# Four phases of an image model: local attention as one stream, new queues and buffers for its loads, wider rings in the width transforms, one copy moved in global attention

## What was changed

- Local attention has no loops left: 512 steps for each phase are written out as one stream over all heads. The score matmuls are three steps ahead across heads too.
- The first head comes in two parts (the first 1024 tokens of the queries, some more of the keys, under a semaphore of their own), the mask in three, and a window's last chunk for each patch of the first four heads is loaded from ScalarE's queue, which also brings identity and mask. Waits for windows are eight instead of four for each group.
- The last chunk's transposes and value matmuls use its real number of keys, so windows and probabilities are no longer zeroed; the head's result is stored in two parts.
- Width transforms: rings of four buffers instead of two, stores on ScalarE's queue.
- Global attention: the copy of the maxima's rows goes from ScalarE (step 12) to VectorE (step 9); VectorE does its subtraction between its two maxima instead of after both; a head's result is stored in four parts.
- At each phase's end the semaphores are cleared by five engines in turn instead of one.

```diff
-        for sem in self.used:
-            self.nc.sync.sem_clear(sem)
+        nc = self.nc
+        engines = (nc.sync, nc.scalar, nc.vector, nc.tensor, nc.gpsimd)
+        for k, sem in enumerate(self.used):
+            engines[k % len(engines)].sem_clear(sem)
...
-    COL_STEP, ROW_STEP, COPY_STEP = 7, 8, 12
+    COL_STEP, ROW_STEP, COPY_STEP = 7, 8, 9
...
-                sp.wait_ge(block_out, QB * (n + 1) + FREE)
-                sp.dma_start(out[b * S:(b + 1) * S, h * hd:(h + 1) * hd].rearrange("(t p) f -> p t f", p=P),
-                             o_head[u][:, :, :]).then_inc(head_stored[u], 16)
+                img = out[b * S:(b + 1) * S, h * hd:(h + 1) * hd].rearrange("(t p) f -> p t f", p=P)
+                for part in range(STORES):
+                    tiles = slice(part * S // P // STORES, (part + 1) * S // P // STORES)
+                    sp.wait_ge(block_out, QB * n + (part + 1) * QB // STORES + FREE)
+                    sp.dma_start(img[:, tiles, :], o_head[u][:, tiles, :]).then_inc(head_stored[u], 16)
...
-            def rows_to_q(mj, u, q0):
-                act.wait_ge(rows_ready, mj + 1)
-                act.activation(q_hm[u][hd:P, bass.ds(q0, GT)], row_ps[hd:P, :], ACT.Copy).then_inc(q_ready, 1)
-
-            def attend(j, u_next, q_next):
+            for kp in range(LEAD):
+                whole(0, kp)
+                high(kp)
+            whole(0, LEAD)
+            for j in blocks_of(act):
                 for kp in range(LEAD, KP + LEAD):
                     high(kp)
-                    if kp == COPY_STEP:
-                        rows_to_q(j + 1, u_next, q_next)
...
+            def rows_to_q(mj, u, q0):
+                dve.wait_ge(rows_ready, mj + 1)
+                dve.tensor_copy(q_hm[u][hd:P, bass.ds(q0, GT)], row_ps[hd:P, :]).then_inc(q_ready, 1)
...
-                    for x in range(2):
-                        reduce_half((j + n) * UNITS, k, x)
+                    reduce_half((j + n) * UNITS, k, 0)
                     if kp + 1 < KP:
                         low(j, kp + 1)
                     else:
                         low(j + 1, 0)
+                    reduce_half((j + n) * UNITS, k, 1)
+                    if kp == COPY_STEP:
+                        rows_to_q(j + 1, u_next, q_next)
...
-    PARTS = 4
-    assert PARTS == HG
+    PARTS = 8
+    STEPS = B * heads // 2 * N
+    ASIDE = 3
+    EARLY_TOKENS = 2 * PR * W
+    EARLY_ROWS = min(H, 2 * PR + k // 2 + 1)
     TWO = 2
+    STORES = 2
...
+        def load_window(eng, b, x, t, ch):
+
+            img = v[b * S:(b + 1) * S, x * HG * vw:(x + 1) * HG * vw].rearrange("(r c) f -> r c f", c=W)
+            _, _, r0, c0 = patch_origin(t, k)
+            n, a = rows_of(ch), r0 + cr * ch
+            eng.dma_start(vwin[x][0:n * wc, t * NC + ch, :],
+                          img[a:a + n, c0:c0 + wc, :]).then_inc(v_loaded[x][t * PARTS // PATCHES], 16)
+
+        def load_mask(eng, vr):
+            eng.dma_start(mask[:, 3 * vr:3 * vr + 3, :],
+                          masks[3 * vr:3 * vr + 3].rearrange("v p n -> p v n").bitcast(BF16)).then_inc(mask_in[vr], 16)
...
+            def load_head(n, u, first_q=0, last_q=S, first_k=0, last_k=S, done=None):
+                done = done or head_loaded[u]
...
+            load_head(0, 0, 0, EARLY_TOKENS, 0, EARLY_ROWS * W, first_loaded)
+            load_first(range(4))
+            load_head(0, 0, EARLY_TOKENS, S, EARLY_ROWS * W, S)
+            load_first(range(4, PATCHES // 2))
             load_head(1, 1)
-            for part in range(2, PARTS):
...
-        def bodies(eng):
-
-
-            with eng.Fori(0, B) as b:
-                for x in range(NHG):
-                    with eng.Fori(0, PAIRS) as a:
-                        yield b * (NHG * PAIRS) + x * PAIRS + a, b, x, a
...
-            for n in range(3):
-                scores(0, n)
-            for pair, b, x, a in bodies(pe):
-                for s in range(N + 2):
-                    if s + 3 < N:
-                        scores(pair, s + 3)
-                    elif s < N:
-                        scores(pair + 1, s + 3 - N)
-                    if s < N:
-                        turn(pair, s)
-                    if s >= 2:
-                        values(pair, s - 2, b, x, a)
+            for s in range(3):
+                scores(s)
+            for s in range(STEPS + 2):
+                if s + 3 < STEPS:
+                    scores(s + 3)
+                if s < STEPS:
+                    turn(s)
+                if s >= 2:
+                    values(s - 2)
...
+            act.dma_start(idt[:, :], ident).then_inc(consts_in, 16)
+            for t in range(ASIDE):
+                load_window(act, 0, 0, t, NC - 1)
+                load_mask(act, t)
...
-            for pair, b, x, a in bodies(act):
-                for s in range(N + 3):
-                    if s < N:
-                        act.wait_ge(bias_ready, pair * N + s + 1)
-                        act.activation(p32[s % SB][:, 0:keys], sc[s % SB][:, 0:keys], ACT.Exp,
-                                       bias=bias[:, s % SB:s % SB + 1], scale=exp_scale).then_inc(exp_done, 1)
-                    if 1 <= s <= N:
-                        m = s - 1
-                        act.wait_ge(pt_ready, pair * N + m + 1)
-                        act.activation(p_hi[m % SB][0:ck, :], pt[m % 2][0:ck, 0:NC * P], ACT.Copy).then_inc(hi_ready, 1)
-                    if s >= 6 and s % 4 == 2:
-                        quad = s // 4 - 1
-                        act.wait_ge(pv_done, pair * QUADS + quad + 1)
-                        sums = ov[quad % 2][:, 0:4 * vw].rearrange("p (t f) -> p t f", f=vw)
-                        act.activation(o_low[quad % 2][:, :, :], sums[:, :, hd + 1:vw], ACT.Copy).then_inc(low_copied, 1)
+            for s in range(STEPS + 4):
+                if s < STEPS:
+                    act.wait_ge(bias_ready, s + 1)
+                    act.activation(p32[s % SB][:, 0:keys], sc[s % SB][:, 0:keys], ACT.Exp,
+                                   bias=bias[:, s % SB:s % SB + 1], scale=exp_scale).then_inc(exp_done, 1)
+                if s + ASIDE < PATCHES:
+                    load_window(act, 0, 0, s + ASIDE, NC - 1)
...
-                dve.memset(vwin[x][:, NC - 1:PATCHES * NC:NC, :], 0.0).then_inc(v_zeroed, 1)
-            for x in range(SB):
-                dve.memset(p32[x][:, :], 0.0).then_inc(consts, 1)
-            dve.wait_ge(consts, CONSTS)
-
-            def maxima(pair, n):
-                dve.wait_ge(sc_ready, pair * N + n + 1)
-                dve.tensor_reduce(neg_max[:, n % SB:n % SB + 1], sc[n % SB][:, 0:keys], AX.X, ALU.max,
+
+            for x in range(2):
+                dve.memset(pt[x][:, (NC - 1) * P:NC * P], 0.0).then_inc(consts, 1)
...
+    RING = 4
...
-        pr = [ph.ps(f"p{k}", [P, 512]) for k in range(4)]
+        x_in = [ph.sb(f"x{u}", [P, FEW, C]) for u in range(RING)]
+        r_in = [ph.sb(f"r{u}", [P, FEW, C]) for u in range(RING)]
+        y = [ph.sb(f"y{u}", [P, FEW, C]) for u in range(RING)]
+        pr = [ph.ps(f"p{k}", [P, 512]) for k in range(2 * RING)]
...
+            load(0, 0)
+            sp.dma_start(m[:, :], matrix).then_inc(m_loaded, 16)
+            for u in range(1, RING):
+                load(0, u)
+            with sp.Fori(0, STEPS // RING - 1) as i:
+                for u in range(RING):
+                    sp.wait_ge(copied, 2 * (RING * i + u) + 2)
+                    load(i + 1, u)
+
+        @block.scalar
+        def _(act):
             def store(i, u):
-                sp.wait_ge(copied, 2 * (2 * i + u) + 2)
+                act.wait_ge(copied, 2 * (RING * i + u) + 2)
                 if inverse:
                     for b in range(B):
-                        sp.dma_start(lines(out, i, u, b), y[u][b * W:(b + 1) * W, :, :]).then_inc(stored[u], 16)
+                        act.dma_start(lines(out, i, u, b), y[u][b * W:(b + 1) * W, :, :]).then_inc(stored[u], 16)
                 else:
-                    sp.dma_start(packed(out, i, u), y[u][:, :, :]).then_inc(stored[u], 16)
-
-            sp.dma_start(m[:, :], matrix).then_inc(m_loaded, 16)
-            for u in range(2):
-                load(0, u)
-            with sp.Fori(0, STEPS // 2 - 1) as i:
-                for u in range(2):
+                    act.dma_start(packed(out, i, u), y[u][:, :, :]).then_inc(stored[u], 16)
+
+            with act.Fori(0, STEPS // RING) as i:
+                for u in range(RING):
                     store(i, u)
```

More of the change, by code:

```diff
@@ L484, in global_attention_phase @@
     HEADS = B * heads
+    STORES = 4
     STAT = 256.0
@@ L725, in attend @@
                                ACT.Copy).then_inc(sums_out, 1)
[L727 to L732, removed]
-                for u in range(2):
-                    with act.Fori(0, QB - 1) as qb:
-                        attend(a * (2 * QB) + u * QB + qb, u, (qb + 1) * GT)
-                    attend(a * (2 * QB) + u * QB + QB - 1, 1 - u, 0)
         @block.vector
```

(121 more changed lines are left out.)

110 lines of the change are left out of this document (52 added, 58 removed).

## What the kernel has to compute

```python
# layers 0 and 2: attention over a 7x7 (layer 0) or 3x3 (layer 2) window, 8 heads of 32
attn = softmax(einsum('bnijd,bijkd->bijk', q, k_nb))      # k_nb: the window's keys
out  = einsum('bnijk,bnijkd->bnijd', attn, v_nb)
# layer 1: spectral filter
xf = rfft2(x, axes=(1, 2)); x = irfft2(softshrink(mlp(xf))) + x
# layer 3: global attention, 4 heads of 64 over all 4096 pixels
atten = softmax(einsum('bihd,bjhd->bijh', q, k) * scale, axis=2)
res   = einsum('bijh,bjhd->bihd', atten, v)
```

## Where the time went without the edit

| what | before |
|---|---|
| time, median of 3 runs | 5574.29 us (5573.16 to 5577.85) |
| the profiled execution's own time | 5586.52 us |
| its span | 5584.7 us |
| PE / DVE / ACT / POOL busy | 84% / 70% / 68% / 44% |
| DMA, mean over the span | 78 GB/s |
| steps of local attention, layer 0 / layer 2, from - to | 256 - 826 us / 2067 - 2507 us |
| width transforms, matmuls from - to | 1314 - 1391 us / 1653 - 1758 us |
| global attention, from - to | 3145 - 5471 us |

### Profiler output for the unedited kernel

The page is one execution under the profiler, slowest core; times in us unless marked ns, Lnnn a source line. Parts: engine busy times, 40 slices in busy tenths (PEclk is TensorE's granted clock), DMA queues, the critical chain, the costliest instruction groups (busy, mean ns, idle before and its releaser), DMA issues. The chain is left out here.

```text
span 5584.7 us, 145469 instructions
## 1 busy us (share of the span) xinstructions
PE 4677.5 (84%) x49125; PEld 3030.6 (54%) x49125; DVE 3887.4 (70%) x7259; ACT 3819.2 (68%) x5887; POOL 2429.7 (44%) x3046
## 2 busy tenths in 40 slices
PE   6669888996764657887967699999999999999997
PEld 4356665663531435665644355555555555555555
DVE  5569886663113547883436688888888888888883
ACT  5469884441222758885725399888989899989893
POOL 4322223330001433333316366666666666666664
PEclk9789998997676878998978799999999999999999
DMA  4455542114336345652226600101010101010105
GB/s 139 144 115 127 116 90 66 56 57 131 80 88 172 125 129 124 140 108 86 84 86 220 177 0 13 26 7 32 1 38 1 39 1 38 1 39 1 38 1 192
DMA packets 561336, 436.68 MB, mean 78 GB/s; under 512 B 225947, under 2 KB 541469, under 8 KB 548893
## 3 DMA queue, kind: packets, MB, share of 16 engines
q1 hardware_dynamic: 561053, 432.94, 29.9%
HBM read 273.11 MB, written 159.74 MB: 78 GB/s over the span
## 5 line engine op out<-in xcount | busy, mean ns | idle before, releaser
L594 POOL TENSOR_TENSOR ga_p_lo<-ga_p,ga_p_hi 128x512 f16<-128x512 f32 x1281 | 1462.5, 1158 | 877.1 <-DVE ga_p_lo L764 822.2
L749 DVE TENSOR_REDUCE ga_part_max<-ga_mx 128x1 f32<-128x512 f32 x2096 | 1367.6, 686 | 198.7 <-PE ga_mx L610 194.8
L705 ACT ACTIVATE ga_p<-ga_st 128x1024 f32<-128x1024 f32 x1027 | 1051.0, 1023 | 245.1 <-PE ga_st L628 194.7
L708 ACT ACTIVATE ga_p_hi<-ga_st 128x1024 f16<-128x1024 f32 x1026 | 1045.8, 1019 | 0.4
L646 PEld LDWEIGHTS ga_o_ps<-ga_v,ga_p_hi 128*128 128x128 f16 x8192 | 755.7, 96 | 294.8 <-issue 156.6
L646 PE MATMUL ga_o_ps<-ga_v,ga_p_hi 128*128 128x65 f16 x8192 | 862.4, 193 | 28.5 <-DVE ga_p_lo L764 27.3
L648 PE MATMUL ga_o_ps<-ga_v,ga_p_hi 128*128 128x64 f16 x8192 | 861.7, 195 | 2.3 <-issue 2.3
L650 PE MATMUL ga_o_ps<-ga_v,ga_p_lo 128*128 128x65 f16 x8192 | 856.8, 192 | 4.6 <-issue 4.6
L610 PE MATMUL ga_mx<-ga_k_hh,ga_q_hl 128*128 128x512 f16 x2096 | 805.5, 385 | 61.9 <-DVE ga_part_max L749 36.2
L626 PE MATMUL ga_st<-ga_q_hl,ga_k_hh 128*128 (+1 forms) x2054 | 782.4, 381 | 11.9 <-issue 10.9
L648 PEld LDWEIGHTS ga_o_ps<-ga_v,ga_p_hi 128*128 128x128 f16 x8192 | 760.6, 97 | 44.3 <-issue 4.3
(11 more groups left out here) (237 smaller groups left out, 8854.9 us busy)
## 6 DMA issues: line engine op xcount, KB each, us to landing
l_q<-qk_local SPq DMA_DIRECT2D x136, 256.0 KB, 5.5
l_k<-qk_local SPq DMA_DIRECT2D x136, 256.0 KB, 7.3
qk_local<-f_qks SPq DMA_DIRECT2D x128, 256.0 KB, 2.8
v_local<-f_vs SPq DMA_DIRECT2D x32, 520.0 KB, 3.1
att_local<-l_o SPq DMA_DIRECT2D x32, 512.0 KB, 5.2
t_a<-att_local SPq DMA_DIRECT2D x32, 512.0 KB
x<-t_y SPq DMA_DIRECT2D x128, 128.0 KB
f_x<-x SPq DMA_DIRECT2D x32, 512.0 KB, 3.9
```

What stands on the lines that cost most here:

```text
L594: pool.tensor_tensor(p_lo[kp % RING][:, h, :], p32[kp % RING][:, h, :], p_hi[kp % RING][:, h, :], ALU.subtract).then_inc(low_pool, 1)
L705: act.activation(p32[kp % RING][:, :, :], st[kp % ST][:, :, :], ACT.Exp, scale=exp_scale)
L708: act.activation(p_hi[kp % RING][:, :, :], st[kp % ST][:, :, :], ACT.Exp, scale=exp_scale).then_inc(exp_done, 1)
L749: dve.tensor_reduce(part_max[:, k // KC, part:part + 1], mx[x][:, :], AX.X, ALU.max).then_inc(mx_read, 1)
```

## Timing with the edit

Faster: a run takes 3.7% less time than it did.

The kernel after takes 5362.5 us (5357.81 to 5376.24, 4 runs), the kernel before 5573.73 us in the same comparison: a ratio of 0.9626, 95% interval 0.9606 to 0.9645.

What follows compares the result with a forecast made beforehand. Each phase had its own limit: VectorE in local attention, DMA in the width transforms, a nearly full TensorE in global attention. Gains 80 + 24 + 26 + 8 = 138 us took 5574 to 5436 us, range 5375 to 5505.

Steps and rivals of the forecast that it cites:

- Global attention, forecast 26 us: Global attention: evening the load regains a quarter of the 4.5% in which TensorE idles, 26 us over 2300.
- Moving the row copy: Global attention: row copy to VectorE, with its two maxima split around the subtraction, evens the load; together 26 us.
- Width transforms, forecast 24 us: Both width transforms wait on DMA; four buffers and an own store queue raise its shares, gaining 14 and 10 us.
- Local attention, forecast 80 us: Both local attention phases, limited by VectorE once running: better starts and fewer drains gain 80 us.
- the starts: Local attention's starved starts lose 48 and 33 us; about half returns, 25 and 18, plus 8 each for earlier first scores.
- the drains: Local attention: one pipeline over all heads removes seven drains per phase, 1 and 2 us each: 7 and 14 us.
- The first score, expected 8 us earlier: Start of each local attention phase: an earlier first score gains 8 us each.
- seven joints: Local attention: seven drains per phase between heads, estimated at 1 us each in the first phase, 2 in the second.
- VectorE as its limit: Second local attention phase: VectorE limits it once running, busy 90.99 of 100 us, 0.77 us per step.
- the steady steps: Local attention once running: nothing is gained there, steps costing 0.96 us in the first phase and 0.77 in the second.
- Clears and split stores, forecast 8 us: Split stores and semaphore clears spread over engines: together 8 us.
- The way to end slower: Unrolled code fetched in full under DMA load: 0.15 us for each of 1024 steps, 154 us, total 5590; slower: chance 0.04.

## Review

### Why the prediction was wrong

The kernel got 211 us faster, 138 were forecast (5436 us, range 5375 to 5505), and 5362.5 us lies below the range. The main cause of the outcome: a new order of VectorE's operations in global attention (71 us), four buffers in the width transforms (65 us) and one stream without loops in local attention (most of 66 us). The first two gave nearly three times what was forecast. Global attention gave 71 us, and it was the order of VectorE's operations alone: in the kernel before, with nothing else changed there, it brought the phase from 2322.3 to 2250.7 us, and taking it out of the kernel after brought it back to 2321.6. The width transforms gave 65, and it was the four buffers: with them and a single queue they took 65.6 + 78.3 us, after 99.1 + 111.4. Local attention gave 66, of which 58 came with the single stream, its finer waits and without the zeroing, while the first loads were the old ones.

**Global attention, forecast 26 us, measured 71: the step that failed.** The forecast read TensorE's idle share, 4.5%, as all that could come back and took a quarter of it, because the change "evens the load"; it named no wait and gave no ground for a quarter. Over the whole phase TensorE stood idle 117.8 us before and 76.9 after, and was busy 2204.5 us before and 2174.6 after with the same 31040 matmuls. So 41 us of the gain came out of idle time, of which they are 35% and not a quarter, and 30 us out of busy time, which the forecast took as fixed. The place of the loss stood in another view of the kernel before, the waits of the weight loads (3300 to 5200 us, before):

```profile
PEld ga_o_ps L646 <- issue: 131.1, 405, 1.4
PEld ga_mx L610 <- DVE ga_part_max L749: 93.1, 208, 1.1
PEld ga_o_ps L646 <- POOL ga_p_lo L594: 84.3, 208, 0.5
```

With the new order alone it has

```profile
PEld ga_mx L610 <- DVE ga_part_max L749: 249.0, 702, 0.9
...
PEld ga_o_ps L646 <- issue: 15.9, 59, 1.2
```

and the wait for GpSimd is gone. The waits in front of the value matmuls (`ga_o_ps`) fell from 215 to 16 us, but those in front of the maxima (`ga_mx`) rose from 93 to 249. Such sums name the place and not the size: the whole phase gained 72 us. By the program's order, GpSimd's subtraction waits for VectorE's of the step before, and VectorE's stood behind a maximum whose matmul comes late in TensorE's step; between the two maxima it is out of the way. A part was not foreseen at all: VectorE made the columns of the maxima (128x4 elements) and the block's output right behind its subtraction, just when GpSimd had started its own, and they took 1140 and 1266 ns, where they take 413 and 659 in the kernel after. Making the columns ahead of the subtraction in the kernel before, with the order otherwise old, gave 54 us by itself. The old order put back in only the two steps concerned cost 35 of the 71 us; what the other fourteen steps gain by was not isolated.

**Moving the row copy, named beside the order as a reason: nothing.** On VectorE at step 9 it is neutral within 1 us with either order. At step 12, in the kernel before, it cost 107 us (2429.8 us), since the next block's scores wait for it. The forecast did not see that the step number, not the engine, was the delicate part.

**Width transforms, forecast 24 us, measured 65: mis-sized.** That they wait on DMA was right. But the shares were expected to rise only from 0.63 to 0.77 and from 0.84 to 0.93. In the kernel after all DMA engines were busy, at 314 and 317 GB/s. TensorE's 51 us of busy time was no floor either and fell to 36 and 44 us: the granted clock over the transforms had been 0.66 of full speed, between its two levels of 1.2 and 2.4 GHz, and rose to 0.87 and 0.76 with the engine fed faster. What was missing was a look at how the queue waits (SyncE's queue over the first transform, before):

```profile
SPq L2155 <- DVE wf_y L2193: 43.0, 13, 6.4
```

For 43 of some 77 us the queue stood in front of a store whose data weren't ready, the next load behind it. But the store only hid the cause: by the program, that load waits for the same copy, since its buffer is in use until then. With two buffers and the stores on a queue of their own SyncE's queue still waited 40.4 us for the copies; the first transform stayed at 98.9 us and the inverse fell to 102.6. With four buffers and one queue it waited 13.7 us. So the second queue, which the forecast counted too, did little.

**Local attention, forecast 80 us, measured 66: the sum near, its parts exchanged.** 59 us were forecast for the starts and 21 for the drains. With the loads of the start put back to one queue, whole head and whole mask, the single stream kept, the two phases took 554.9 and 436.8 us, against 545.4 and 438.6 after and 588.8 and 461.0 before. The new loads are worth 9.5 us in layer 0 and nothing in layer 2 by these traces; two more traces with the new loads, at 543 and 430 us, make it up to 11.6 and 6.5. The rest is worth 33.9 and 24.2. The first score, expected 8 us earlier, came 6.2 us earlier in each phase, counted from the load of the identity matrix. The forecast also had all windows behind two whole heads: in the kernel before, those of the first 8 of 16 patches stood behind one head and the mask, and their issue waited 4.4 us for VectorE to zero the windows. The second queue did not shorten the wait for windows: 35.3 us with it in layer 0, 35.8 without. The Trainium skill, page "DMA: Bandwidth & Descriptors", section "Issuing engines are not separate DMA queues", says that transfers started by several engines run on the same 16 DMA engines and only the time to issue them is saved; these two waits, and the transform that stayed at 98.9 us with its own store queue, agree.

What the forecast took for 1 to 2 us at each of seven joints, the places where one loop body ends and the next begins, was more: in layer 0, 160 us into the phase, the single stream with the old loads was only 7 steps ahead of the kernel before; by an estimate from the steps left (418 and 411, at 0.96 us each) some 27 of its 33.9 us came after that. Windows of the kernel before around the joint between the two images (with length, PE, weight loads, VectorE, ScalarE, GpSimd, clock, DMA, GB/s):

```profile
555.00:560.00 5.00, 4.87 (x59) 3.70 (x58) 5.00 (x16) 4.81 (x13) 1.35 (x6) 1.00 0.34 83
560.00:565.00 5.00, 1.42 (x21) 1.03 (x19) 1.66 (x5) 0.77 (x2) 0.99 (x3) 0.92 0.40 85
565.00:570.00 5.00, 1.97 (x8) 1.20 (x9) 0.86 (x2) 2.56 (x4) 0.38 (x2) 0.50 1.05 186
570.00:575.00 5.00, 5.00 (x40) 4.28 (x39) 3.77 (x8) 3.56 (x9) 0.57 (x3) 0.56 1.01 223
575.00:580.00 5.00, 4.76 (x59) 3.48 (x58) 4.80 (x13) 4.78 (x14) 1.35 (x6) 1.00 0.63 145
```

and the waits there (553 to 575 us):

```profile
PEld l_sc L994 <- issue: 4.6, 1, 4.6
...
ACT L1048 <- issue: 4.4, 1, 4.4
```

All engines stand for about 5 us, TensorE and ScalarE with nothing in the profile to wait for. The queues that bring instructions moved 8 packets between 553 and 575 us and none between 530 and 550, which fits code being fetched for the loop's jump (argued, not shown). After that gap the clock is at its lower level of 1.2 GHz for some 10 us and TensorE is busy 5.00 of 5 us with 40 matmuls instead of 59: the joint is paid a second time. In layer 0 of the kernel after no such place is left; 545 to 575 us there:

```profile
545.00:575.00 30.00, 28.57 (x353) 20.41 (x354) 30.00 (x81) 28.26 (x73) 9.41 (x41) 1.00 0.60 133
```

Layer 2 differs in two ways. The forecast had VectorE as its limit (90.99 of 100 us), but ScalarE (92.14) and TensorE (89.80) were as near. And where the forecast had no change in the steady steps, they became a little slower. A settled stretch before, to be set against 30.00 us of TensorE busy with 326 matmuls and 102 VectorE operations after:

```profile
2160.00:2190.00 30.00, 27.77 (x335) 19.92 (x330) 28.47 (x104) 29.04 (x93) 11.98 (x52) 1.00 0.62 134
```

TensorE is now full, and 2 to 3% fewer instructions fit into the same time; why was not isolated. The second difference: in the trace after, TensorE was held up for some 2 us near 2260 us, after which its clock stayed at the lower level:

```profile
2255.00:2260.00 5.00, 3.83 (x41) 2.91 (x40) 4.41 (x16) 3.96 (x13) 1.75 (x8) 1.00 0.78 164
2260.00:2265.00 5.00, 4.28 (x32) 3.29 (x32) 2.12 (x7) 2.57 (x9) 0.97 (x4) 0.50 0.32 78
...
2270.00:2285.00 15.00, 15.00 (x116) 11.67 (x115) 10.14 (x35) 10.09 (x31) 4.28 (x18) 0.54 0.57 120
```

The two traces at 430 us have no such stretch, so the 438.6 us of this one are some 8 us more than the same code took elsewhere. What held TensorE up is open.

**Clears and split stores, forecast 8 us.** Everything outside these phases became 8.8 us shorter, but the same stretches took 1993.3 to 2001.1 us in kernels that all have the new clears, and 1999.5 to 2002.6 in those with the old ones. It is not resolved. In global attention the split stores, moved together with the row copy, gave nothing.

**The way to end slower, code fetched in full, at 154 us:** it did not come. The settled steps of layer 0 are no slower (81 VectorE operations in 30 us, and as many in a full stretch before). Those of layer 2 are, by 2 to 3% of 0.73 us and so by some 0.02 us each, where 0.15 us was named; whether code has a part in it is open.

### What to carry to other kernels

Do not size a gain by a share of an engine's idle time or by a guessed DMA share: here both terms were under-read by more than half. Look for the wait that holds the phase (the weight loads' for a pipelined TensorE, the queue's own for a DMA-fed phase), and take its sum as a pointer, since waits move: 215 us of them made way for a gain of 72. When an operation is moved to another engine, check at which step its reader needs it; when a short operation takes six times its minimum, look at what runs on the neighbouring engine at that moment and move it. A load queued behind a store that waits for data calls for more buffers before it calls for a second queue, because the load's own buffer may not be free either.

### What the runs showed of the hardware that was not expected

A VectorE operation on 4 elements per partition can last as long as GpSimd's operation beside it. Timeline of the kernel before (start, us), VectorE and GpSimd in one block:

```profile
3605.87 1.16 POOL L594 TENSOR_TENSOR ga_p_lo<-ga_p,ga_p_hi 128x512 f16<-128x512 f32 x1 [0.81 <-DVE ga_p_lo L764]
3605.93 1.15 DVE L754 TENSOR_SCALAR ga_max_cols<-ga_neg_max 128x4 f16<-128x4 f32 x1
```

It ends at 3607.08, 0.05 us after GpSimd's at 3607.03. In the kernel after the same pair starts 0.78 us apart, and VectorE's is over in 0.41 us, again just behind GpSimd's end (3630.74 and 3630.77):

```profile
3629.58 1.16 POOL L599 TENSOR_TENSOR ga_p_lo<-ga_p,ga_p_hi 128x512 f16<-128x512 f32 x1 [0.81 <-DVE ga_p_lo L760]
...
3630.36 0.41 DVE L746 TENSOR_SCALAR ga_max_cols<-ga_neg_max 128x4 f16<-128x4 f32 x1
```

Without GpSimd beside it, it takes 177 ns. VectorE's maxima, which read PSUM, run beside the same GpSimd operations at 671 to 694 ns throughout. The Trainium skill, page "SBUF — State Buffer", section "Who interferes with whom", describes a port pair that VectorE and GpSimd share; where a VectorE instruction uses it, whoever issues first holds it for the whole instruction and the other blocks fully. The two end times agree with that, as far as GpSimd's spans, which are rough, can show it.

The DMA engines moved full what the shares of before promised in one transform and more in the other: 199 GB/s at a share of 0.63 had pointed to 316 when full, 220 at 0.84 to 262. Full, they moved 314 and 317 GB/s, and 342 with one queue and four buffers in the first transform.
